# AdaLN block with mixture of experts: the routed pairs' loop with down two pairs behind the products

### What is the reference?

```python
probs = softmax(xt @ w_router)
top_w, top_i = top_k(probs, 4)
top_w = top_w / sum(top_w)
cw = zeros((T, E)).at[arange(T)[:, None], top_i].add(top_w)
g = silu(einsum('td,edh->teh', xt, we1)) * einsum('td,edh->teh', xt, we3)
g = g * cw[:, :, None]
moe_out = einsum('teh,ehd->td', g, we2)
shared = silu(xt @ ws1) * (xt @ ws3) @ ws2
out = shared / 5 + moe_out * 4 / 5
x = x + gb * out
```

### What was edited?

Down of a pair comes two iterations behind its gate and up products instead of one; the transposes of the rows are issued two pairs ahead instead of one; gate and up stand first in the iteration, on all three compute engines alike. TensorE loads the registers of 24 pairs up front, in three loads, and replaces them by eight pairs when pairs 8 and 16 have been worked. The destinations get a place for every pair in a buffer (`aside`, second half) that is free by then, and the wait for a place to come free is dropped.

```diff
         aside = at("aside", free[0] + 8 * E, [P, 2, NTL])
+        dest = aside[:, 1, :].bitcast(I32)
...
-        dest = sb("dest", [P, RING, 2], I32)
...
                     nc.gpsimd.indirect_dma_start(
-                        out=yb, out_offset=bass.IndirectOffsetOnAxis(ap=dest[:, r, i:i + 1].bitcast(U32), axis=0),
+                        out=yb, out_offset=bass.IndirectOffsetOnAxis(ap=dest[:, 2 * n + i:2 * n + i + 1].bitcast(U32), axis=0),
...
             x_hi(0)
-            for n in range(NPAIR + 1):
-                if n + 1 < NPAIR:
-                    x_hi(n + 1)
-                if n > 0:
-                    g_rows_hi(n - 1)
+            for n in range(NPAIR + 2):
                 if n < NPAIR:
                     silu_rows(n)
-                if n > 0:
-                    y_rows(n - 1)
+                if n == 0:
+                    x_hi(1)
+                if n + 2 < NPAIR:
+                    x_hi(n + 2)
+                if 0 <= n - 1 < NPAIR:
+                    g_rows_hi(n - 1)
+                if 0 <= n - 2:
+                    y_rows(n - 2)
...
-                if n >= RING:
-                    dve.wait_ge(s_back[n % RING], 32 * (n // RING))
-                nc.vector.tensor_tensor(dest[:, n % RING, :], ends[:, n % RING, :, 0].bitcast(I32),
+                nc.vector.tensor_tensor(dest[:, 2 * n:2 * n + 2], ends[:, n % RING, :, 0].bitcast(I32),
                                         aside[:, 0, 2 * n:2 * n + 2], ALU.max).then_inc(s_rg, 1)
...
             x_lo_rows(0)
             for n in range(NPAIR + 1):
-                if n + 1 < NPAIR:
-                    x_lo_rows(n + 1)
-                if n > 0:
-                    g_rows_lo(n - 1)
                 if n < NPAIR:
                     g_rows(n)
+                if n == 0:
+                    x_lo_rows(1)
+                if n + 2 < NPAIR:
+                    x_lo_rows(n + 2)
+                if 0 <= n - 1:
+                    g_rows_lo(n - 1)
...
-            AHEAD = 8
-            expert = [[nc.alloc_register(PE_ENGINE, f"expert{a}_{n}") for n in range(2 * AHEAD)] for a in range(2)]
-
-            def load_experts(n):
-                if n % AHEAD == 0 and n < NPAIR:
-                    pe.load(expert[n // AHEAD % 2], places[0:1, 2 * NTL + 2 * n:2 * NTL + 2 * n + 2 * AHEAD])
+
+            HELD = 24
+            expert = [nc.alloc_register(PE_ENGINE, f"expert{n}") for n in range(2 * HELD)]
+
+            def load_experts(first, end, to):
+
+                pe.load(expert[2 * to:2 * (to + end - first)], places[0:1, 2 * NTL + 2 * first:2 * NTL + 2 * end])
...
             pe.wait_ge(s_places, 3)
-            load_experts(0)
+            for first in range(0, HELD, 8):
+                load_experts(first, first + 8, first)
             rows_back(0)
-            of = None
-            for n in range(NPAIR + 1):
-                if n + 1 < NPAIR:
-                    rows_back(n + 1)
-                if n > 0:
+            of = {}
+            for n in range(NPAIR + 2):
+                done_pairs = n - 2
+                if done_pairs > 0 and done_pairs % 8 == 0 and HELD + done_pairs <= NPAIR:
+                    load_experts(HELD + done_pairs - 8, HELD + done_pairs, done_pairs - 8)
+                if n < NPAIR:
+                    of[n] = experts_of(n)
+                    rows_gate_up(n, of[n])
+                if n == 0:
+                    rows_back(1)
+                if n + 2 < NPAIR:
+                    rows_back(n + 2)
+                if 0 <= n - 1 < NPAIR:
                     g_back(n - 1)
-                was = of
-                load_experts(n + 1)
-                if n < NPAIR:
-                    of = experts_of(n)
-                    rows_gate_up(n, of)
-                if n > 0:
-                    rows_down(n - 1, was)
+                if 0 <= n - 2:
+                    rows_down(n - 2, of[n - 2])
```

More of the change, by code:

```diff
@@ L1749, in _ @@
             down(UNITS_FIRST - 1)
-            AHEAD = 8
-            expert = [[nc.alloc_register(PE_ENGINE, f"expert{a}_{n}") for n in range(2 * AHEAD)] for a in range(2)]
-            def load_experts(n):
-                if n % AHEAD == 0 and n < NPAIR:
-                    pe.load(expert[n // AHEAD % 2], places[0:1, 2 * NTL + 2 * n:2 * NTL + 2 * n + 2 * AHEAD])
+            HELD = 24
+            expert = [nc.alloc_register(PE_ENGINE, f"expert{n}") for n in range(2 * HELD)]
+            def load_experts(first, end, to):
+                pe.load(expert[2 * to:2 * (to + end - first)], places[0:1, 2 * NTL + 2 * first:2 * NTL + 2 * end])
             def experts_of(n):
-                regs = expert[n // AHEAD % 2]
-                return [pe.snap(regs[2 * (n % AHEAD) + i], min_val=0, max_val=E - 1) for i in range(2)]
+                return [pe.snap(expert[2 * (n % HELD) + i], min_val=0, max_val=E - 1) for i in range(2)]
             def row(w, e, first, end):
```

### What did one profiled run look like?

One profiled execution on the slowest core, in us unless ns is written; L12 is line 12 of the kernel. 1 busy time (PEld: TensorE's weight loads), 2 busy tenths in 40 slices (PEclk: granted clock), 3 DMA queues, 4 the chain that ended last, 5 costly groups with the idle time before them and its releaser, 6 DMA issues.

```text
span 413.8 us, 8376 instructions
## 1 busy us (share of the span) xinstructions
PE 344.2 (83%) x2372; PEld 312.1 (75%) x2372; DVE 274.3 (66%) x742; ACT 198.8 (48%) x437; POOL 235.4 (57%) x328
## 2 busy tenths in 40 slices
PE   4988999997989996685755999989989899899650
PEld 2777899996989984574644888879878788788540
DVE  1969888899788764177885544444545545338987
ACT  2536677657455574266341554545555555432110
POOL 1577997578588788876770355555555655620000
PEclk9969999999889998899686999999999999999995
DMA  7264400000002259932223565555555554259812
GB/s 239 80 226 120 130 14 26 14 14 2 31 29 87 86 170 343 360 124 96 105 100 93 136 174 137 175 161 146 163 153 153 159 154 128 90 199 411 318 52 76
DMA packets 54733, 56.65 MB, mean 137 GB/s; under 512 B 17441, under 2 KB 47009, under 8 KB 54689
## 3 DMA queue, kind: packets, MB, share of 16 engines
q1 hardware_dynamic: 46688, 34.34, 28.2%
q0 software_dynamic: 6912, 19.93, 12.9%
q10 hardware_dynamic: 1088, 1.84, 1.3%
HBM read 31.56 MB, written 24.53 MB: 136 GB/s over the span
## 4 chain that ended last, share of the span: by engine, by line
POOL 30%; PE 28%; DVE 16%; issue 16%; ACT 5%; DMA 2%; SPq 1%; DVEq 0%; POOLq 0%; ACTq 0%
POOL xg_rows L570 11%; PE ps L1449 9%; PE ps L1450 6%; PE ps L1451 6%; POOL rstd L525 6%; POOL hrow L555 5%; PE ps L1775 2%; ACT xT_hi L826 2%; DVE y_in L1231 2%; POOL x L543 2%; POOL veps L522 2%; POOL x L546 2%; PE ps L1805 2%; DVE gT_lo L1391 2%; DVE y_in L1233 1%
## 5 line engine op out<-in xcount | busy, mean ns | idle before, releaser
L597 POOL DMA_INDIRECT y_rows<-y_sb,dest x80 | 76.7, 959 | 72.3 <-ACT y_sb L851 58.5
L570 POOL DMA_INDIRECT xg_rows<-hrow,slot_u x64 | 66.8, 1044 | 22.9 <-issue 20.6
L1449 PE MATMUL ps<-rpool 128*128 128x256 f32 (+3 forms) x228 | 71.0, 311 | 4.0 <-DVE rpool L977 3.8
L1451 PE MATMUL ps<-rpool 128*128 128x256 f32 (+3 forms) x228 | 67.9, 298 | 0.0
L1450 PE MATMUL ps<-rpool 128*128 128x256 f32 (+3 forms) x228 | 67.9, 298 | 0.0
L1384 DVE TENSOR_TENSOR xT_lo<-ps,xT_hi 128x512 fp32r<-128x512 f32 x40 | 27.7, 692 | 42.3 <-ACT xT_hi L826 42.3
L1449 PE MATMUL ps<-w_hi_routed,xT_hi 128*128 x160 | 49.4, 309 | 3.8 <-issue 3.8
L1449 PEld LDWEIGHTS ps<-rpool 128*128 128x128 f32 x228 | 45.6, 200 | 6.2 <-DVE rpool L977 5.4
L1450 PEld LDWEIGHTS ps<-rpool 128*128 128x128 f32 x228 | 45.8, 201 | 0.5
L1451 PEld LDWEIGHTS ps<-rpool 128*128 128x128 f32 x228 | 45.6, 200 | 0.6
L1450 PE MATMUL ps<-w_lo_routed,xT_hi 128*128 x160 | 45.8, 286 | 0.0
(11 more groups left out here) (218 smaller groups left out, 939.5 us busy)
## 6 DMA issues: line engine op xcount, KB each, us to landing
xs<-xg_rows SPq DMA_DIRECT2D x80, 128.0 KB
y_in<-y_rows SPq DMA_DIRECT2D x8, 1024.0 KB, 13.6
w_raw_routed<-in_L_ffn_we_dram SPq DMA_DIRECT2D x4, 768.0 KB, 9.3
xg_rows<-empty SPq DMA_DIRECT2D x1, 2304.0 KB, 8.2
x_in<-in_L_attn_x_dram SPq DMA_DIRECT2D x16, 128.0 KB, 2.2
out_dram<-x SPq DMA_DIRECT2D x16, 128.0 KB, 1.8
wmod_sb<-in_L_wmod_dram ACTq DMA_DIRECT2D x3, 512.0 KB, 7.6
w_raw_routed<-in_L_ffn_we_dram SPq DMA_DIRECT2D x1, 1536.0 KB, 13.6
```

What stands on the lines that cost most here:

```text
L570: nc.gpsimd.indirect_dma_start(out=xg, out_offset=bass.IndirectOffsetOnAxis(ap=slot_u[:, t, k:k + 1].bitcast(U32), axis=0), in_=hrow[:, t, ...
L597: nc.gpsimd.indirect_dma_start(out=yb, out_offset=bass.IndirectOffsetOnAxis(ap=dest[:, r, i:i + 1].bitcast(U32), axis=0), in_=y_sb[:, r, i ...
L1449: nc.tensor.matmul(dst, w[0], x_[0], start=first, stop=False)
L1451: return nc.tensor.matmul(dst, w[1], x_[0], start=False, stop=last)
```

### How fast was the old version?

| what | value |
|---|---|
| time, median of 3 runs | 415.58 us (415.37 to 417.0) |
| the profiled execution's own time | 415.56 us |
| its span | 413.8 us |
| mean granted TensorE clock over the span | 0.944 |
| busy share of the span: PE, DVE, ACT, POOL | 83%, 66%, 48%, 57% |
| the same in the stretch 310 to 320 us, of 10 us | PE 9.69, DVE 5.11, ACT 5.25, POOL 5.77 us, clock 1.00 |
| start of the first and of the last pair's silu (r_silu, L842) | 226.93 us, 357.96 us |
| first rows transposed (L1775), after 3.19 us of waiting for their load | 220.59 us |
| "issue" in the chain at the four later register loads | 1.06, 0.92, 0.90, 0.93 us |
| y_in loads issued (rows read back) | 366.69 us |

### What happened to the run time?

Change in run time: -4.2%.

| what | before | after |
|---|---|---|
| time, median | 415.5 us (10 runs, 414.35 to 417.0) | 397.43 us (10 runs, 396.58 to 400.71) |
| ratio, 95% interval | | 0.9575 (0.9547 to 0.9602) |
| the profiled execution's own time, and its span | 415.56 us, 413.8 us | 398.57 us, 396.7 us |
| first to last start of the routed silu | 131.0 us | 111.5 us (226.61 to 338.06) |
| last silu to the start of the last store | 6.24 us | 8.92 us |

The kernel became 4.25% faster. The three stretches of the table tell where: the loop gave back 19.6 us, the time until the last store took 2.7 us of it, and the rest of the kernel kept its length. (The first silu came 0.3 us earlier. The table's stretches are of the two profiled executions, whose spans differ by 17.1 us.)

A forecast was written before the change was run, and what follows sets the result against it. TensorE's own work, 2.89 us a pair, was to set the pace: from 415.5 us, 16.5 us less in the loop and about 1.5 us at the start gave 398.0 us, range 393 to 405 us.

The forecast's parts named there:

- TensorE's wait: Routed stage: TensorE idles 0.40 us of 3.29 us a pair, waiting on VectorE's gT_lo; its own work is 2.89 us.
- The register loads: Routed loop: stalls of about 0.9 us before; the two loads left in the loop add 1.8 us.
- The sum: Routed loop, first to last silu: 131.0 us becomes 39 x 2.89 = 112.7 plus 1.8, 114.5 us, 16.5 us less.
- The start: Front of the routed stage: the first pair's products no longer wait for the second pair's rows, about 1.5 us gained.
- The added register loads: Front of the routed stage: the two added loads fall in TensorE's wait for rows; no cost put on them.
- the end: Behind the routed stage: the shared units and the sums just move earlier; no change in length put on them.
- The destinations: Routed loop: a place for every pair's destinations only takes a wait from VectorE; no size put on it.
- The other side: Routed loop: rows needed earlier; row loads or stores then hold pairs to 3.5 us, about 421 us; slower 0.03.

### Why was the prediction right, and where it was not?

**The main cause.** The kernel became faster because two loops of waits that held the routed pairs were opened together, 3.29 us through VectorE's gT_lo and down, and close behind it 3.18 us through silu, r_g and the transposes of r_g; TensorE's own work of 2.81 us a pair sets the step now. First to last silu fell from 131.0 to 111.5 us. The moves belong together: down two pairs behind alone, on the old order, gave 416.85 us against 415.83; the change with down put back to one behind took 471.6 us; with the rows put back to one ahead, 429.95 us; with four destination places in turn, 406.16 us; with the registers loaded as before, 399.35 us against 397.43, so they matter little. That gate/up ahead of the transposes of r_g is what opens the second loop is read from the timelines (with down alone moved, those transposes started 0.05 us behind r_g, in the changed kernel 1.95 us); it was not put back alone.

**TensorE's wait.** The prediction saw TensorE idle 0.40 us of 3.29 in each pair, for VectorE's gT_lo, and its own work as 2.89 us. The changed kernel runs a pair in 2.81 us, because one of the two restarts in a pair (a first product of 0.20 instead of 0.12 us) fell away with the waits. The mechanism was right. It put the whole 0.40 us on the one loop, though, and mentioned the second only in passing. With down alone moved, the second held the pair at 3.18 us and the kernel gained nothing; from rows of the kernel before, 3.05 us had been expected. The summed waits of the kernel before do not show this, since they name only the engine that came last; its timeline does, where the transposes of r_g start 0.05 us behind r_g.

The busy time of the matmuls does not show such waits. The Trainium skill's Perfetto Trace Analysis, section Identifying the Most-Contended Engine, says that for TensorE it is not a good measure of how close the engine is to its limit, and names, among others, the weight loads' busy share to use instead. The traces agree: from 250 to 260 us before, matmuls showed 9.97 of 10 us busy and weight loads 8.98, while the pairs came 3.2 to 3.3 us apart; in the new loop, at 2.81 us a pair, weight loads show 10.00 in seven of the ten stretches from 230 to 330 us.

**The register loads.** The two left in the loop were put at 1.8 us together; they cost 1.05 (pairs of 3.36 and 3.31 us instead of 2.81). And the four of before had cost 1.27 us each, 5.1 in all, not the 0.9 read from the chain, since the pair around a load was longer by more than the visible gap. So the loads gave back about 4 us, but not by their number: with four loads in the new order the loop is only 0.8 us longer. In the new order a load stands behind the six down products, in the old one behind the two transposes of r_g; why it is cheaper there was not tried.

**The sum.** The loop was forecast 16.5 us shorter and was 19.6: the 35 steps without a load had taken 3.23 us in the mean, the 37 of the changed kernel take 2.83 (39 x 0.40 = 15.6 us), and the loads give the other 4. Of the 3.1 us beyond the forecast, 2.3 come from the step (2.83 us, not 2.89) and 0.8 from the loads. Two smaller terms went the other way. The start was put at 1.5 us gained; the first silu came 0.3 us earlier, though counted from the first transposes (220.59 before, 221.50 after) it is 1.2 us; TensorE's last products ahead of the stage already began 1.0 us later in that execution (215.48 against 214.47). The added register loads did fall in the wait for the first rows, 3.09 us after and 3.19 before. And the end was taken to "just move earlier": it grew by 2.7 us, as GpSimd, at 2.53 us a pair, did not keep up with the last four pairs, which come 2.38 to 1.05 us apart. So 398.0 forecast and 397.43 measured lie closer than the terms do, and that closeness is luck: the loop gave 3.1 us more than forecast, the start and the end about 4 us less.

**The destinations.** The prediction said that a place for every pair only takes a wait from VectorE, and put nothing on it. That step failed, though the total does not suffer by it, since the change has the places. Down two behind makes the store of a pair one pair later, so that its place in a ring of four comes free after VectorE wants it: with the ring put back VectorE waited 40.5 us for stores to land, and about four tenths of the gain were gone (406.16 us, 2.6% under its runs of before, instead of 4.25%).

**The other side.** The danger named, rows or stores that hold a pair to 3.5 us, did not come, but it was closer than thought. SyncE issues without a pause in the new loop, 2.82 us a pair: two engines are at their end at once. One pair did wait for its rows, 0.6 us, and took 3.64 us. With two thirds of down's products left out, the kernel took 395.96 us and the loop still 2.77 us a pair, waiting for rows. The Trainium skill's DMA: Bandwidth & Descriptors, section Issuing engines are not separate DMA queues, says that issuing from several engines only saves the issuing time, usually small beside the transfer itself. Here it is the sum that counts: four loads a pair at 0.33 us each and the loading of their addresses make 2.56 us a pair at best, beside TensorE's 2.81. Whether loads issued from a second engine would help was not tried.

### What carries over to other kernels?

When an engine waits once in every iteration, list all the loops that pass through it, with their lengths: opening the longest gains only its lead over the next, here 0.1 us of 0.4. When work is moved an iteration back, look again at every ring that it releases, above all one released by a store's landing, and at the queue that has to drain behind the last iteration. And once the fullest engine is dense, count the issuing engines as well.

### What did the runs show of the hardware?

- A scatter of 128 rows took 3.0 to 4.8 us from issue to landing inside the loop (the nine on the chain of waits of the kernel with four destination places), and 2.43 us for the last one of the stage in the changed kernel; the 0.96 us that GpSimd is busy with it is part of both.
- SyncE's loads of rows take 0.33 us each to issue, but in the changed kernel 12 of the 160 took 0.5 to 1.2 us, and a pair's issuing then 2.9 to 3.6 us instead of 2.56; that is most of what lifts the mean to 2.8. Why these take longer was not tried. In this stretch of its timeline (x2 is both loads of a pair) such an issue, one of 0.86 us, is in the last line but one:

```profile
305.75 0.85 SPq L454 DMA_DIRECT2D xs<-xg_rows  x2
306.78 0.85 SPq L459 DMA_DIRECT2D ends<-xg_rows  x2
308.33 0.85 SPq L454 DMA_DIRECT2D xs<-xg_rows  x2
309.37 1.38 SPq L459 DMA_DIRECT2D ends<-xg_rows  x2
311.42 0.85 SPq L454 DMA_DIRECT2D xs<-xg_rows  x2
```

- The granted clock stayed at 1.00 (2.4 GHz) from 230 to 360 us in the new loop, with TensorE busy nearly without a gap.
